# Attention tiles of a graph kernel: sums one batch behind the weighting, more buffers, the bias added at the start

**Profiler page.** One profiled execution on the slowest core, in us unless ns is written; L12 is line 12 of the kernel. 1 busy time (PEld: TensorE's weight loads), 2 busy tenths in 40 slices (PEclk: granted clock), 3 DMA queues, 4 the chain that ended last, 5 costly groups with the idle time before them and its releaser, 6 DMA issues. The chain is left out here.

```text
span 3904.7 us, 37126 instructions
## 1 busy us (share of the span) xinstructions
PE 2025.0 (52%) x10027; PEld 1491.3 (38%) x10027; DVE 1630.3 (42%) x3580; ACT 924.8 (24%) x2406; POOL 1982.0 (51%) x2054
## 2 busy tenths in 40 slices
PE   3550007500016500004599974777777777149995
PEld 2320004200003300003599973444444444049995
DVE  4334444433336433338300014555655565451223
ACT  2114421100002000003133323444444444021110
POOL 3777775777767777763122212444444443403331
PEclk8555556555556555556799996777887787559997
DMA  4666664766653766651312334455455544224434
GB/s 120 207 205 202 203 214 149 219 210 204 205 186 131 239 210 206 206 185 56 112 36 79 122 94 136 127 158 159 148 153 156 155 147 142 57 83 163 141 100 125
DMA packets 260180, 600.56 MB, mean 154 GB/s; under 512 B 54528, under 2 KB 147037, under 8 KB 259663
## 3 DMA queue, kind: packets, MB, share of 16 engines
q0 software_dynamic: 94688, 260.18, 23.3%
q1 hardware_dynamic: 140348, 313.51, 22.2%
q10 hardware_dynamic: 25011, 25.36, 2.7%
HBM read 341.66 MB, written 258.21 MB: 154 GB/s over the span
## 5 line engine op out<-in xcount | busy, mean ns | idle before, releaser
L1297 POOL DMA_INDIRECT sb_layer_state<-dram_table,sb_src_at x1176 | 1147.6, 976 | 438.2 <-issue 437.6
L1335 DVE SCALAR_TENSOR_TENSOR sb_layer_state<-sb_layer_state,sb_keep_neg 128x256 f32<-128x256 f32 x1173 | 570.6, 486 | 914.0 <-DMA sb_layer_state<-dram_table,sb_src_at 836.8
L1689 POOL DMA_INDIRECT sb_att_at_src<-dram_head_table,sb_tile_src x416 | 413.6, 994 | 548.8 <-DVE sb_new L1963 369.8
L2384 PEld LDWEIGHTS ps_L_ffn_h<-sb_new,sb_L_ffn_w_in 128*128 128x128 f32 x3840 | 450.0, 193 | 9.6 <-issue 1.9
L2384 PE MATMUL ps_L_ffn_h<-sb_new,sb_L_ffn_w_in 128*128 128x128 f32 x3840 | 451.1, 276 | 2.4 <-ACT sb_new L2428 2.4
L1434 PE MATMUL ps_layer_y<-sb_ident,sb_layer_state 128*128 128x128 f32 x6 | 2.1, 448 | 838.6 <-DVE sb_layer_state L1335 838.6
L1764 PE MATMUL ps_att_sum<-sb_new,sb_cur 128*128 128x272 f32 x832 | 327.5, 546 | 115.4 <-DVE sb_new L1963 107.1
L2534 POOL DMA_INDIRECT dram_L_ffn_rows_out<-sb_new,sb_L_ffn_place x120 | 118.0, 983 | 493.7 <-DVE sb_new L2481 282.3
L2396 PE MATMUL ps_L_ffn_o<-sb_L_ffn_w_out,sb_new 128*128 128x256 f32 x1408 | 323.4, 379 | 0.0
L1434 PEld LDWEIGHTS ps_layer_y<-sb_ident,sb_layer_state 128*128 128x128 f32 x6 | 0.9, 204 | 839.7 <-DVE sb_layer_state L1335 839.7
L1911 DVE TENSOR_TENSOR sb_new<-ps_att_h,sb_edge_rows 128x528 f32<-128x528 f32 x208 | 146.1, 702 | 354.3 <-PE ps_att_h L1737 354.1
(11 more groups left out here) (395 smaller groups left out, 2976.1 us busy)
## 6 DMA issues: line engine op xcount, KB each, us to landing
dram_states<-sb_layer_state SPq DMA_DIRECT2D x165, 896.0 KB, 4.4
dram_head_states<-sb_cur SPq DMA_DIRECT2D x52, 1088.0 KB, 5.4
sb_L_ffn_w_in<-in_L_ffn_w_dram SPq DMA_DIRECT2D x38, 512.0 KB
sb_layer_state<-dram_table,sb_src_at POOLq DMA_INDIRECT x1176, 3.0
sb_att_nodes<-dram_tile_nodes SPq DMA_DIRECT2D x52, 256.0 KB, 6.2
sb_L_ffn_w_in<-in_L_ffn_W_dram SPq DMA_DIRECT2D x11, 1024.0 KB
sb_L_ffn_w_out<-in_L_ffn_W_dram SPq DMA_DIRECT2D x11, 1024.0 KB
sb_L_ffn_w_out<-in_L_ffn_w_dram SPq DMA_DIRECT2D x19, 512.0 KB
```

The source lines that it names most:

```text
L1297: pool.indirect_dma_start(out=state[:, c % U, :], out_offset=None, in_=table, in_offset=bass.IndirectOffsetOnAxis(ap=g.src_at[:, c:c + 1], ...
L1335: dve.scalar_tensor_tensor(out=state[:, c % U, :], in0=state[:, (c - 1) % U, :], scalar=g.keep_neg[:, c:c + 1], in1=state[:, c % U, :], op ...
L1689: pool.indirect_dma_start(out=at_src[:, t % SLOTS, :], out_offset=None, in_=table, in_offset=bass.IndirectOffsetOnAxis(ap=g.tile_src[:, t: ...
L2384: last = pe.matmul(ps_h[:, s, (j * HC + c) * P:(j * HC + c + 1) * P], w_in[:, k, j, half, c * P:(c + 1) * P], row_t[:, s, half * P:(half + ...
```

**Starting point.**

| what | value |
|---|---|
| median of three runs | 3910.93 us |
| the profiled execution, its span | 3907.92 us, 3904.7 us |
| TensorE matmul / weight load busy | 52% / 38% of the span |
| VectorE / ScalarE / GpSimd busy | 42% / 24% / 51% |
| attention loop, 2700 to 2800 us: TensorE, VectorE, ScalarE, GpSimd | 76.44, 59.13, 47.84, 47.85 us busy of 100 |
| granted TensorE clock in that stretch | 0.80 of full speed |
| one `front` of a pair: encoding, then spreading, at the higher clock (from 2869.31 and 2869.61) | 0.37 and 1.16 us |
| the same at the lower clock (from 2866.96 and 2867.50) | 0.60 and 1.60 us |
| wait of TensorE before `turn_back` (2861.37) | 1.48 us |
| ScalarE's two passes of `build_spread` (from 2857.93) | 1.14 and 1.15 us |
| the other three of GpSimd's scatters behind the loop | 0.98 to 1.00 us |
| VectorE's idle time before the loop's first product (2426.03) | 18.95 us |
| VectorE's idle time before the product, 2700 to 3200 us | 190.8 us, all put to TensorE's `front` |

**Computes.**

```python
def _L1_gnn_ref(x, W, a_src, a_dst, edge_W, edge_b, bias, edge_attr, edge_index):
    h = (x @ W.T).reshape(n, H, D)                      # H = 8 heads, D = 32
    src, dst = (edge_index[0], edge_index[1])           # 50000 edges, sorted by dst
    h_src = h[src]
    h_dst = h[dst]
    alpha = jnp.einsum('ehd,hd->eh', h_src, a_src) + jnp.einsum('ehd,hd->eh', h_dst, a_dst)
    enc = jax.nn.relu(edge_attr @ edge_W.T + edge_b).reshape(-1, H, D)
    alpha = alpha + jnp.sum(enc * h_dst, axis=-1)
    alpha = jnp.where(alpha >= 0, alpha, 0.2 * alpha)
    amax = jax.ops.segment_max(alpha, dst, num_segments=n)
    ex = jnp.exp(alpha - amax[dst])
    denom = jax.ops.segment_sum(ex, dst, num_segments=n)
    attn = ex / jnp.maximum(denom[dst], 1e-10)
    out = jax.ops.segment_sum(h_src * attn[..., None], dst, num_segments=n)
    return out.reshape(n, H * D) + bias
```

**Patch.** The sums of both quads move one step behind the weighting; each engine's order is rearranged so that two fronts stand before the first sums; `part` gets five buffers in place of four, the 0/1 matrices (`hot`) four in place of two, and `prod` a buffer of its own; the bias is added to `x` at the start of the attention and no longer behind the loop.

```diff
--- before.py
+++ after.py
@@ -1581,6 +1581,7 @@
     BATCHES = TILES // B
     W, A, L = D + 2 * H, D + H, HD + 1
     QUART, SLOTS = TILES // 4, 3 * B
+    PARTS = 5
     R = 5
     sem = lambda n: g.sem(name + "_" + n)
     rows_loaded, stack_in, nodes_in, flags_in = (sem("rows_loaded"), [sem(f"stack_in{k}") for k in range(2)],
@@ -1619,9 +1620,9 @@
         flat = lambda tile: tile[:].rearrange("p b f -> p (b f)")
         cur, new, spare = flat(g.cur), flat(g.new), g.edge_flat[:]
         state = cur[:, 0:2 * B * W].rearrange("p (s t f) -> p s t f", s=2, t=B)
-        hot = cur[:, 2 * B * W:2 * B * W + 2 * 4 * P].rearrange("p (s t j) -> p s t j", s=2, t=4)
-        part = new[:, 0:16 * W].rearrange("p (s t f) -> p s t f", s=4, t=4)
-        prod = new[:, 16 * W:16 * W + 4 * A].rearrange("p (t f) -> p t f", t=4)
+        hot = cur[:, 2 * B * W:2 * B * W + 4 * 4 * P].rearrange("p (s t j) -> p s t j", s=4, t=4)
+        part = new[:, 0:4 * PARTS * W].rearrange("p (s t f) -> p s t f", s=PARTS, t=4)
+        prod = sb("prod", [P, 4, A])
         renc = spare[:, 0:4 * A].rearrange("p (s t f) -> p s t f", s=2, t=2)
         runs64 = spare[0:B * H, 4 * A:4 * A + P]
         arg64 = spare[0:B * H, 4 * A + P:4 * A + 2 * P]
@@ -1761,7 +1762,7 @@
                     for t in range(4 * k, 4 * k + 4):
                         if t >= 2:
                             pe.wait_ge(evicted, t - 1)
-                        pe.matmul(ps_sum[:, t % 2, 0:W], hot[:, k % 2, t % 4, :], part[:, k % 4, t % 4, :],
+                        pe.matmul(ps_sum[:, t % 2, 0:W], hot[:, k % 4, t % 4, :], part[:, k % PARTS, t % 4, :],
                                   start=True, stop=True).then_inc(summed, 1)
 
                 pe.wait_ge(rows_loaded, 16 * (NB // R))
@@ -1770,17 +1771,18 @@
                         _, blocks = nc.values_load_multi_w_load_instructions(
                             g.tile_block[0:1, B * s:B * (s + 1)], engines=[mybir.EngineType.PE], min_val=0, max_val=NB - 1)
                         front(PAIRS * s, blocks)
-                    if s >= 3:
-                        sums(QUADS * (s - 3) + 1)
                     if 1 <= s <= BATCHES:
                         turn_scores(s - 1)
                     if s < BATCHES:
                         front(PAIRS * s + 1, blocks)
+                    if s >= 3:
+                        sums(QUADS * (s - 3))
+                    if s < BATCHES:
                         front(PAIRS * s + 2, blocks)
                     if 1 <= s <= BATCHES:
                         turn_back(s - 1)
-                    if 2 <= s <= BATCHES + 1:
-                        sums(QUADS * (s - 2))
+                    if s >= 3:
+                        sums(QUADS * (s - 3) + 1)
                     if s < BATCHES:
                         front(PAIRS * s + 3, blocks)
 
@@ -1834,10 +1836,10 @@
 
                     act.wait_ge(back_turned, i + 1)
                     for k in range(QUADS * i, QUADS * (i + 1)):
-                        if k >= 4:
-                            act.wait_ge(summed, 4 * (k - 3))
+                        if k >= PARTS:
+                            act.wait_ge(summed, 4 * (k - PARTS + 1))
                         both = ps_b[:, P:2 * P].rearrange("p (a t h) -> p a t h", a=2, t=B)
-                        act.copy(part[:, k % 4, :, D:W].rearrange("p t (a h) -> p a t h", a=2),
+                        act.copy(part[:, k % PARTS, :, D:W].rearrange("p t (a h) -> p a t h", a=2),
                                  both[:, :, 4 * (k % 2):4 * (k % 2) + 4, :]).then_inc(parts_in, 1)
 
                 def evict(k):
@@ -1864,19 +1866,20 @@
                 for s in range(BATCHES + 3):
                     if s < BATCHES:
                         positive(PAIRS * s)
-                    if s >= 3:
-                        evict(QUADS * (s - 3) + 1)
                     if s < BATCHES:
                         positive(PAIRS * s + 1)
+                    if s >= 3:
+                        evict(QUADS * (s - 3))
+                    if 1 <= s <= BATCHES:
+                        raise_scores(s - 1)
                     if s + 1 < BATCHES:
                         build_spread(s + 1)
                     if s < BATCHES:
                         positive(PAIRS * s + 2)
                     if 1 <= s <= BATCHES:
-                        raise_scores(s - 1)
                         send_parts(s - 1)
-                    if 2 <= s <= BATCHES + 1:
-                        evict(QUADS * (s - 2))
+                    if s >= 3:
+                        evict(QUADS * (s - 3) + 1)
                     if s < BATCHES:
                         positive(PAIRS * s + 3)
 
@@ -1899,7 +1902,8 @@
                 dve.tensor_scalar(other[:], g.part_index[:], -1.0, None, ALU.mult)
                 dve.memset(stack[:], 1.0).then_inc(ready, 1)
                 dve.memset(flags[:, :, :, P:P + 1], -BIG).then_inc(ready, 1)
-                dve.wait_ge(ready, 3)
+                dve.tensor_tensor(x[:], x[:], bias.unsqueeze(1).broadcast_to([P, NB, D]), ALU.add).then_inc(ready, 1)
+                dve.wait_ge(ready, 4)
 
                 def product(p):
 
@@ -1959,16 +1963,16 @@
                 def weigh(k):
 
                     dve.wait_ge(parts_in, k + 1)
-                    p = part[:, k % 4, :, :]
+                    p = part[:, k % PARTS, :, :]
                     dve.tensor_tensor(p[:, :, 0:D].rearrange("p t (h l) -> p t h l", h=H),
                                       by_head(at_src[:, slots(4 * k, 4), 0:A])[:, :, :, 0:HD],
                                       p[:, :, D:A].unsqueeze(3).broadcast_to([P, 4, H, HD]), ALU.mult).then_inc(weighed, 1)
 
                 def build_hot(k):
 
-                    if k >= 2:
-                        dve.wait_ge(summed, 4 * (k - 1))
-                    dve.tensor_tensor(hot[:, k % 2, :, :], g.tile_node[:, 4 * k:4 * k + 4].unsqueeze(2).broadcast_to([P, 4, P]),
+                    if k >= 4:
+                        dve.wait_ge(summed, 4 * (k - 3))
+                    dve.tensor_tensor(hot[:, k % 4, :, :], g.tile_node[:, 4 * k:4 * k + 4].unsqueeze(2).broadcast_to([P, 4, P]),
                                       g.ramp[:].unsqueeze(1).broadcast_to([P, 4, P]), ALU.is_equal).then_inc(hot_built, 1)
 
                 for s in range(BATCHES + 2):
@@ -1979,26 +1983,25 @@
                         product(PAIRS * s)
                     if last:
                         scan_up(s - 1)
-                    if new:
-                        product(PAIRS * s + 1)
-                    if last:
                         scan_down(s - 1)
+                    if old:
+                        build_hot(QUADS * (s - 2))
                     if last:
                         argue(s - 1)
                     if new:
+                        product(PAIRS * s + 1)
                         reduce_quad(QUADS * s)
                     if last:
                         cut_tops(s - 1)
                     if old:
                         weigh(QUADS * (s - 2))
-                        build_hot(QUADS * (s - 2))
                     if new:
                         product(PAIRS * s + 2)
+                    if old:
+                        build_hot(QUADS * (s - 2) + 1)
+                        weigh(QUADS * (s - 2) + 1)
+                    if new:
                         product(PAIRS * s + 3)
-                    if old:
-                        weigh(QUADS * (s - 2) + 1)
-                        build_hot(QUADS * (s - 2) + 1)
-                    if new:
                         reduce_quad(QUADS * s + 1)
 
 
@@ -2052,7 +2055,6 @@
 
                 heads_of = lambda ap: ap.rearrange("p r (h d) -> p r h d", h=H)
                 row = at_src[:, 8:8 + 2 * R, :].rearrange("p (i r) f -> p i r f", i=2)
-                ch.link(dve.tensor_tensor(x[:], x[:], bias.unsqueeze(1).broadcast_to([P, NB, D]), ALU.add))
                 for i in range(NB // R):
                     cols = slice(R * i, R * (i + 1))
                     for k in range(R):
```

**Predicted.** TensorE's order was taken to set the attention loop's pace. A gain of 143 us over 52 batches plus 6.5 us from the bias addition, 150 us in sum, gave 3762 us, range 3715 to 3830.

**After the run.** New time over old: 0.9483, so faster.

The changed kernel takes 3708.81 us (median of four runs, 3706.25 to 3718.17) against 3913.41 us for the kernel before measured beside it: a ratio of 0.9483, 95% interval 0.9463 to 0.9502. That is 204.6 us less.

A forecast was written before the change was run, and what follows sets the result against it.

The forecast's parts named there:

- the half clock behind both waits: Attention loop: what follows TensorE's waits of 1.48 and 1.39 us runs near half clock, 0.54 granted.
- the lag of one batch: Attention loop: sums use weights one batch old, removing TensorE's wait before the sums, 1.39 us; 2.76 us a batch gained overall.
- The wait ahead of the back transposes: TensorE in the attention loop: waits 1.48 us for VectorE before the back transposes; the change mostly removes this.
- the size of a batch: Attention loop, laid out by durations: 14.3 us a batch against 17.06, a gain of 143 us over 52 batches.
- the front of a pair at full clock: TensorE in the attention loop: four fronts a batch, about 1.75 us each with their gaps.
- The sums: TensorE in the attention loop: two sums a batch at full clock, 2.4 us each.
- 10.9 us of VectorE's work in a batch: Attention loop of the kernel before: VectorE busy about 10.9 us of each 17.06 us batch.
- The third product does wait for ScalarE: VectorE's third product waits about 2 us, as ScalarE builds the spread matrix (2.3 us) before the third positive part.
- The bias addition: Behind the loop: moved to the start, where VectorE idles 18.95 us, it gives back 6.5 us from GpSimd's first scatter.
- The way to a slower kernel that was named: Loop: later store delays node load, spread matrix waits every batch, clock stays half; 17.6 us a batch, about 3935 us; slower 0.04.

The follow-up runs named there:

- another run: Kernel before, register loads kept, with two unread 128x128 by 128x256 products in each of TensorE's two waits of 1.4 us: 3920.65 us, ratio 1.0024.

**Why the prediction had the sign and the mechanism right and the size too small.**

**The main cause of the measured 204.6 us.** In the kernel before, TensorE's fixed order put the back transposes and one quad's sums right behind results that VectorE made in the same step. TensorE idled 1.48 and 1.39 us for them in every batch of 17.06 us, and 0.61 to 0.91 us more ahead of the other quad's sums. Just behind the first of these waits (it ended at 2861.37) its granted clock fell to 0.50 (from 2861.60 on), and it stayed there for over 6 us: four tiles' sums took 3.96 us in place of 2.36, and the products of a front 1.60 in place of 1.16. VectorE idled 5.55 us for that front. The prediction put the half clock behind both waits; the second of them passed at half clock already. With the change no sum waits for VectorE, and 38 of 48 batches (without the shorter ones at the ends of the loop) take about 12.9 us, at full clock. Nine take about 14.6 us, and the clock fell in these nine and in no other of the 48. The loop from first to last product fell from 869.8 to 676.1 us, 193.7 of the 198.5 us by which the profiled span fell.

**How much is the clock.** With TensorE given products that nobody reads in its two longer waits, and with no change of the program's order, the kernel before took 3795.38 us against 3909.12 for its control (both spread block 0 for every tile and load no block numbers). Its clock went from 0.80 to 1.00, and a batch from 17.06 to 14.80 us. So filling the gaps alone is worth 113.7 us, over half of the change's gain. The Trainium skill, "TensorE: Matmul & The Clock Gate", section "Part 1: The HAM clock gate (the "warmup" mystery)", says that "the default state is throttled, and activity releases the throttle"; this case agrees, with extra work making the kernel 2.9% faster. The other 90 us or so (from 14.80 to 12.9 us in most batches) hold the waits themselves, and the 6.5 us behind the loop; beyond that they weren't measured apart, and as the unread products take time too, the split is a rough one.

**Lag or order.** The prediction gave the gain to the lag of one batch. That was half the story. With the lag alone, in the old orders, the kernel took 3754.18 us; with the new orders alone and no lag 3761.97 us; with both 3708.81. Each is worth about 150 us of 205, because both take away the same wait: with the orders alone TensorE waited 4.4 us in 400 us for the weighing, where the kernel before waited 50.0. The wait ahead of the back transposes goes with the orders only; the prediction had it go "mostly", and with the full change it is gone. All three kernels have the further buffers and the early bias. With two 0/1 matrices in place of four the changed kernel took 3787.53 us; what the buffers give alone wasn't tried.

**The step that failed: the size of a batch.** The prediction laid out 14.3 us a batch, 2.76 less than before and 143 us in all. Most batches took 12.9 us, 1.4 less than that. The term at fault is the front of a pair at full clock. It was put at about 1.75 us "with their gaps"; from the start of one front to TensorE's next instruction it takes 1.41 us (2863.80 to 2865.21). Four of them are 1.4 us a batch, 71 us over the loop, more than the miss of 51 us in the loop. The trace of before had shown it: two fronts that stand back to back there start at 2857.01 and 2858.42, 1.41 us apart. The sums, put at 2.4 us a quad, take 2.2 to 2.3 us. About 15 us of the 71 came back through the nine batches in which the clock still fell (some 1.7 us each), which the prediction had not foreseen either. The forecast's 10.9 us of VectorE's work in a batch add up durations that overlap (it is busy 10.11 us in that batch); nothing hangs on it.

**A term not foreseen.** TensorE idles about 1.0 us (31.3 us in 30 batches) ahead of a step's first front while its sequencer loads eight block numbers. In the kernel before this gap was 0.3 us (6.5 in 22). It took back some of what the fronts were oversized by.

**What held.** The third product does wait for ScalarE, which builds the spread matrix before the third positive part: 1.87 and 2.11 us in two batches read, forecast about 2. The bias addition was worth 6.5 us as forecast: the stretch from the first scatter to the rows behind it fell from 21.3 to 14.8 us, and the scatter that had taken 7.50 us takes 1.03. At the start the addition makes the first gather take 8.90 us, but the first product waits for TensorE there, 9.32 us. The Trainium skill, "GPSIMD Engine Reference", section "8. Key points", names contention of GpSimd with VectorE instructions "with two SBUF inputs"; the addition has two, and the trace agrees at both places.

**The way to a slower kernel that was named.** The store was to delay the load of the nodes so that building the spread matrix waits in every batch. It waited once in 400 us, for 0.3 us.

**What stays open.** The first product starts 3.4 us later after the change (2429.4 against 2426.0). VectorE's first instruction of the attention comes 6.3 us later (2411.08 against 2404.79), so the delay arises in the stages ahead, whose code is the same; no run isolates it. The load of the block numbers took a median of 0.59 us with the full change and 0.92 in the kernel before, 1.68 with the unread products beside it, and 1.57 with the new orders alone; what stretches it wasn't tried. With the new orders alone TensorE idled 2.08 us a batch ahead of the first front against 1.04 with the full change, which would make up the 53 us between the two, but no run isolates this. And why the clock falls in nine batches of the changed kernel and not in the others, with gaps of about the same length, stays open.

**What to carry to other kernels.**

A short wait of TensorE costs more than its length when the granted clock falls behind it: read the clock in stretches of a microsecond or less around the waits, not as a mean, and price the work behind a removed wait at full clock. Two remedies for one wait don't add up, so test each alone before giving either the credit. When laying out an engine's queue by hand, take the pitch from start to start at the clock that will hold, and measure several batches: one batch alone can be the odd one.

**What the runs showed of the hardware that had not been expected.**

Unread products made a kernel faster by 113.7 us (3909.12 to 3795.38 us), the clock going from 0.80 to 1.00. In the kernel before, the clock fell from 1.00 to 0.50 once in every batch, in those read about 0.2 us behind the end of a wait of 1.48 us; the wait of 1.39 us next to it began after the fall. In another run it followed a gap of 2.35 us, at full clock for the first 1.5 us behind it and at 0.50 after that. The length of the last gap alone doesn't decide it in these traces: the changed kernel has a wait of 1.10 us and a gap of about 1.0 us in nearly every batch, and the clock fell in about one batch of five; with the lag alone, the clock was still 1.00 for 5 us behind a wait of 2.27 us. And a load of eight numbers into TensorE's registers takes from 0.59 to over 2 us, followed by some 2 us of decoding, which shows as TensorE's idle time (about 0.3, 1.0 and 2.35 us in three kernels).
